# A decoder layer on one core: the opening of the cross attention in a new order, row measurements moved into the loop before it

## The chip, the cores and the metric

The kernel runs on one core of one Trainium2 chip. The metric is the device time of one execution in microseconds (us); a lower one is better. A difference of less than 0.2% (about 3 us) can hardly be told from no change here.

## The reference

One decoder layer on x of shape (16, 128, 512), float32, three blocks, each behind a layer norm and added to x:

```
x = x + linear_attention(layernorm(x))      # 32 heads of 64, relu on q and k, kv = k^T v, q kv / (q . sum k), Wo, bo
x = x + cross_attention(layernorm(x), ctx)  # 32 heads of 16; ctx (16, 128, 256) gives k and v
x = x + ffn(layernorm(x))                   # 4 bit weights, silu(gate) * up, down, RMS norm
```

The cross attention, for each of the 16 batches of 128 rows:

```
q = layernorm(x) @ Wq;  k, v = split(ctx @ Wkv)
q, k = rope(q, pos), rope(k, pos)           # two axes, 4 frequencies each
w = softmax(q k^T / sqrt(16));  out = (w v) @ Wout + bout
```

## The kernel before

All matrix products that must be exact to float32 are split: a high part rounded to the fast format, a low part with the rest, and three products high x high, high x low, low x high for each tile of 128 (matmul_split, L48). So each projection needs a high part (written by ScalarE as a rounding copy) and a low part (VectorE: the value minus its high part).

Every engine's queue is written out by hand in the order in which it is to run; engines wait for each other by counting semaphores, and a waiting instruction holds everything behind it on its engine. There is no planner.

The linear attention (linear_attention, L136) goes over 8 groups of 4 heads, and in each over 16 batches: one step is project_kv, k_by_v, numerator, turn_o and project_o on TensorE, with ScalarE copying out of PSUM, and on VectorE place_kv, divide, low_o and add_y. add_y adds a batch's 128 x 512 piece to x, so a row of x is final after the eighth group. Two groups are one pass of a loop; the loop runs three passes, and the first two groups stand ahead of it. Behind the loop the last steps are written out, mixed with the first work of the cross attention: it transposes the context (turn_ctx), normalises the first rows (variances on VectorE, one power on GpSimd, normalise on VectorE), transposes them (turn_x) and projects them (project_q, project_k).

The cross attention (CrossAttention, L628) handles one batch after another. For each: project q, k and v; copy them to rows (ScalarE); rotate (GpSimd, three instructions over 128 x 512, with the batch's tables in tables_now that VectorE copies there); fill the slots (fill_slots on VectorE: the high part twice by a rounding copy, the low part by a subtraction, 64 columns a head); transpose the slots in four pieces for q and four for k (turn_q, turn_k) through one PSUM bank, ps_s, with a copy by ScalarE after each; logits in four pieces c = 0 to 3; row maxima of each (VectorE, from PSUM, single buffer); the maxima transposed and brought by two DMAs into two rows of the query columns (place_max); the logits once more, transposed and with the maximum taken off (logits_t); exponential (ScalarE); weigh_values; turn_out; the scaling by the sums; turn_attn; project_out.

Step s of the loop (tensor_step, scalar_step, vector_step, pool_step) works on several batches at once: it finishes batch s-1, has the logits and maxima of batch s and s+1, turns the slots of s+1 and projects s+2. In a step a projection is cut at tiles of three products, and turns of slots stand between: q tile 0, turn_q(1), q tile 1, turn_k(1), q tiles 2 and 3.

The opening is what lies between the linear attention and the first loop step, s = 2: tensor_head, scalar_head and vector_head for batches 0 and 1, and then steps 0 and 1 of the ordinary shape. In it VectorE also measures all sixteen rows of x (bn_stats in row_statistics) in four parts, each followed by its variances and a power on GpSimd (BATCHES = 0, 2, 4, 10, 16), splits the low part of the output weight (output_weight_low), and has rounded the identity matrix at the end of the linear attention (round_identity). Wout is loaded once the last add_y is done, into the tile `more`.

## Time and profile before

| | us |
|---|---|
| median of 3 runs | 1555.79 (1554.65 to 1557.16) |
| the profiled execution, its own time | 1555.24 |
| its span, first to last instruction | 1553.4 |
| TensorE (PE) busy | 1512.4 (97%) |
| VectorE (DVE) busy | 829.5 (53%) |
| ScalarE (ACT) busy | 570.7 (37%) |
| GpSimd (POOL) busy | 512.8 (33%) |

The linear attention ends at 884.35 us of the span, the opening of the cross attention runs to 944.24, its loop and last steps to about 1200, and the feed forward to the end. A matmul's duration in the trace overlaps the next one's, so the distance between starts tells more than the duration.

### The profile page before, as it was taken

How to read it: one execution, taken by the hardware profiler on the slowest of the kernel's cores; microseconds unless marked ns; L12 is line 12 of the kernel's file. 1: busy time of each engine (PE TensorE's matmuls, PEld its weight loads, DVE VectorE, ACT ScalarE, POOL GpSimd, SP SyncE). 2: the span in 40 equal slices, each digit the busy share in tenths (PEclk: the TensorE clock that was granted, in tenths of full speed). 3: DMA queues.
4: the chain of work that ended last, by engine and by line, in shares of the span. 5: the costliest groups of instructions: out<-in, count | busy, mean ns of one | idle time of the engine just before them, and what ended most of it. 6: DMA issues, size and time to landing. Idle time of an engine off the chain costs nothing.

```text
span 1553.4 us, 25719 instructions
## 1 busy us (share of the span) xinstructions
PE 1512.4 (97%) x9310; PEld 1243.5 (80%) x9310; DVE 829.5 (53%) x1782; ACT 570.7 (37%) x1096; POOL 512.8 (33%) x367
## 2 busy tenths in 40 slices
PE   7999999999999999999999989999999989999998
PEld 5888888888888888888888867777777667888886
DVE  5543343334333333333333786666666798676767
ACT  4331222122112212121121355556556656444453
POOL 2431204004004012040040354444434768364643
PEclk9999999999999999999999979999999999999999
DMA  5110100101001001001000100000000000000001
GB/s 170 55 55 1 55 1 1 55 0 55 1 2 55 1 1 55 2 1 62 0 1 1 41 10 9 9 5 8 8 5 10 13 11 4 1 1 28 15 13 55
DMA packets 35327, 34.00 MB, mean 22 GB/s; under 512 B 12163, under 2 KB 27538, under 8 KB 35222
## 3 DMA queue, kind: packets, MB, share of 16 engines
q1 hardware_dynamic: 35222, 32.60, 6.4%
q8 instruction: 67, 1.10, 0.3%
q14 instruction: 38, 0.31, 0.1%
HBM read 27.87 MB, written 4.19 MB: 21 GB/s over the span
## 4 chain that ended last, share of the span: by engine, by line
PE 92%; DVE 4%; issue 2%; DMA 1%; ACT 1%; POOL 0%; SPq 0%; DVEq 0%; ACTq 0%; POOLq 0%
PE c_ps_g L2148 9%; PE a_kv_ps L50 8%; PE a_kv_ps L52 8%; PE a_kv_ps L51 8%; PE c_ps_y L2164 7%; PE a_q_ps L50 4%; PE a_q_ps L52 4%; PE a_q_ps L51 4%; PE a_last_ps L50 4%; PE a_last_ps L52 4%; PE a_last_ps L51 4%; PE a_kvm_ps L406 4%; PE a_num_ps L415 4%; PE b_ps_s L861 3%; PE b_ps_l L877 2%; PE b_ps_x L50 2%
## 5 line engine op out<-in xcount | busy, mean ns | idle before, releaser
L538 DVE COPY a_kv_diag<-a_kvm_ps 64x130 f32<-64x130 f32 x256 | 74.4, 291 | 480.3 <-PE a_kvm_ps L406 478.5
L2241 DVE SCALAR_TENSOR_TENSOR c_acc<-c_ps_g,c_gu_s,c_acc 128x512 f32<-128x512 f32 x264 | 191.6, 748 | 65.3 <-ACT c_acc L2215 34.2
L313 ACT ACTIVATE a_k_rows<-a_kv_ps 128x256 f32<-128x256 f32 x128 | 49.0, 383 | 401.4 <-PE a_kv_ps L52 401.4
L276 POOL TENSOR_TENSOR a_odd<-raw,ones 128x1024 fp32r<-128x1024 f32 (+1 forms) x12 | 29.2, 2471 | 270.6 <-PE a_last_ps L52 270.6
L561 DVE TENSOR_TENSOR x<-x,a_last_ps 128x512 f32<-128x512 f32 x128 | 87.9, 687 | 32.8 <-PE a_last_ps L52 32.4
L328 ACT ACTIVATE a_q_cols<-a_q_ps 128x512 f32<-128x512 f32 x64 | 38.1, 598 | 177.8 <-PE a_q_ps L52 177.8
L50 PE MATMUL a_kv_ps<-even,a_h_colsh 128*128 128x512 f32 x256 | 103.2, 403 | 0.0
L52 PE MATMUL a_kv_ps<-even,a_h_colsl 128*128 128x512 f32 x256 | 101.9, 398 | 0.0
L2148 PE MATMUL c_ps_g<-even,c_w_gu 128*128 128x512 f32 x288 | 92.8, 406 | 9.0 <-DVE c_acc L2241 2.9
L51 PE MATMUL a_kv_ps<-even,a_h_colsh 128*128 128x512 f32 x256 | 101.5, 396 | 0.0
L50 PE MATMUL a_kv_ps<-a_odd,a_h_colsh 128*128 128x512 f32 x256 | 100.1, 391 | 0.0
L52 PE MATMUL a_kv_ps<-a_odd,a_h_colsl 128*128 128x512 f32 x256 | 100.0, 390 | 0.0
L51 PE MATMUL a_kv_ps<-a_odd,a_h_colsh 128*128 128x512 f32 x256 | 99.7, 389 | 0.0
L276 POOL TENSOR_TENSOR even<-raw,ones 128x1024 fp32r<-128x1024 f32 (+1 forms) x9 | 21.9, 2463 | 232.4 <-PE a_last_ps L52 232.4
L1327 POOL TENSOR_TENSOR raw<-raw,b_tables_now 128x512 f32<-128x512 f32 x31 | 41.9, 1352 | 153.5 <-DVE b_tables_now L1174 129.0
L2248 POOL TENSOR_TENSOR c_acc<-c_acc 128x512 f32<-128x512 f32 x43 | 55.6, 1293 | 97.6 <-ACT c_acc L2220 90.2
L406 PEld LDWEIGHTS a_kvm_ps<-a_v_rows,a_k_rows 128*128 128x128 f32 x512 | 76.7, 189 | 10.6
L1208 DVE TENSOR_REDUCE b_row_max<-b_ps_l 128x8 f32<-128x1024 f32 x64 | 77.9, 1218 | 9.4 <-PE b_ps_l L877 9.4
L2215 ACT ACTIVATE c_acc<-c_ps_g,c_gu_s 128x512 f32<-128x512 f32 x88 | 59.8, 687 | 57.5 <-PE c_ps_g L2148 57.2
L415 PE MATMUL a_num_ps<-a_kv_diag,a_q_cols 128*128 128x130 f32 x512 | 78.2, 275 | 0.3 <-issue 0.3
L406 PE MATMUL a_kvm_ps<-a_v_rows,a_k_rows 128*128 128x130 f32 x512 | 77.9, 274 | 0.0
L2148 PEld LDWEIGHTS c_ps_g<-even,c_w_gu 128*128 128x128 f32 x288 | 52.6, 192 | 22.3 <-issue 4.7
(399 smaller groups left out, 3981.8 us busy)
## 6 DMA issues: line engine op xcount, KB each, us to landing
raw<-in_L_attn_Wk SPq DMA_DIRECT2D x8, 512.0 KB, 4.7
raw<-in_L_attn_Wv SPq DMA_DIRECT2D x8, 512.0 KB, 6.2
raw<-in_L_attn_Wq SPq DMA_DIRECT2D x8, 512.0 KB, 3.7
raw<-in_L_attn_Wo SPq DMA_DIRECT2D x8, 512.0 KB, 7.0
x<-in_x SPq DMA_DIRECT2D x3, 1024.0 KB, 11.1
out_x<-x SPq DMA_DIRECT2D x3, 1024.0 KB, 4.4
normed<-in_ctx SPq DMA_DIRECT2D x16, 128.0 KB, 2.0
raw<-in_L_xattn_Wq SPq DMA_DIRECT2D x1, 1024.0 KB, 5.4
```

The lines of the kernel that those rows point to most:

```text
L50: pe.matmul(out, stationary[0], moving[0], start=first, stop=False)
L51: pe.matmul(out, stationary[0], moving[1], start=False, stop=False)
L52: return pe.matmul(out, stationary[1], moving[0], start=False, stop=last)
L406: mm = pe.matmul(kvm_ps[:, j * 2 * AUG:(j + 1) * 2 * AUG], k_rows[p][:, j * P:(j + 1) * P], v_rows[p][:, 2 * j:2 * j + 2, :].rearrange("p ...
L415: mm = pe.matmul(num_ps[:, j * 2 * AUG:(j + 1) * 2 * AUG], q_cols[s // 4 % 2][:, j, s % 4 * P:(s % 4 + 1) * P], kv_diag[s % 2][:, j, :], s ...
L538: ins = dve.tensor_copy(kv_diag[p][at, :, AUG * e:AUG * (e + 1)], kvm_ps[at, 0:PAIRS * 2 * AUG].rearrange("p (j e) -> p j e", j=PAIRS) [:, ...
L561: dve.tensor_tensor(x[:, b, :], x[:, b, :], y_ps[:, :], ALU.add).then_inc(y_added, 1)
L1208: dve.tensor_reduce(self.row_max[:, :, 4 * c:4 * c + 4], self.ps_l[:, :, :].rearrange("p (r i) k -> p r i k", r=2), AX_X, ALU.max).then_in ...
L2148: mm = pe.matmul(self.psum("group", n, q), self.w_gu[c][:, a * self.KT + k, :], self.x_cols[tb % 2][s][:, k, :], start=s == 0, stop=s == 1)
L2164: mm = pe.matmul(self.ps_y[:, t, :], h[term // 2][:, t * P:(t + 1) * P], w[term % 2], start=c == 0 and term == 0, stop=c == self.C - 1 and ...
L2215: act.activation(self.acc[n % 2][:, a, :], self.psum("group", n, a), ACT.Copy, scale=self.gu_s[:, a, n % self.C, 0:1]).then_inc(self.first ...
L2241: dve.scalar_tensor_tensor(acc, self.psum("group", n, q), self.gu_s[:, a, n % self.C, k:k + 1], acc, ALU.mult, ALU.add).then_inc(self.summ ...
```

## The change

- VectorE measures rows 0 to 11 of x inside the linear loop, behind each add_y of the second group of a pass (measure_early; the last pass's measurements are those that count). Rows 12 to 15 are measured in step 1 (measure_last). There are two parts of variances and powers instead of four (BATCHES = 0, 12, 16).
- The slots' high parts of q of batch 0, k of batch 1 and q of batch 1 are written by ScalarE (slots_high); VectorE does their low parts only.
- The opening is written out in the heads: step 0 goes into them, and step 1 has a shape of its own. The key slots of batch 1 are turned into the halves of ps_t (turn_second_k, turn_second_q).
- Projections of q and out are issued by single products (product), so that turns of slots can stand between any two. In the loop: q products 0 to 2, turn_q(1), 3 to 7, turn_k(1), 8 to 11; out products 0 to 4, turn_k(3), 5 to 11.
- The output weight is loaded earlier, into its own place; its high part goes by ScalarE in two halves, its low part by GpSimd in two halves. The identity is rounded by GpSimd at the start. The exponential's table is loaded by ScalarE between two of the last steps of the linear attention. The biases of batches 0 to 3 and the second power come last in GpSimd's opening.

```diff
@@ linear attention, GpSimd, start
         pool.memset(attention.half_pi[:, :], math.pi / 2).then_inc(attention.half_pi_set, 1)
+        attention.round_identity(pool)
@@ linear attention, ScalarE, behind the loop
         high_o(TOTAL - 2, 0)
+        attention.load_exponential(act)
         attention.copy_k(act, 0)
@@ linear attention, VectorE, steps and behind the loop
                 add_y(n0 + s - 4, (s - 4) % NB)
+                if not first and s - 4 >= NB:
+                    attention.measure_early(dve, n0 + s - 4, s - 4 - NB)
...
-        dve.wait_ge(y_added, done(TOTAL - NB + 1))
         attention.variances(dve, 0)
...
-        attention.round_identity(dve)
@@ CrossAttention
+    def product(self, pe, out, stationary, moving, i):
+        k, a, b = i // 3, (0, 0, 1)[i % 3], (0, 1, 0)[i % 3]
+        return pe.matmul(out, stationary[a][:, k, :], moving[b][:, k, :], start=i == 0, stop=i == 3 * self.KT - 1)
...
+    def turn_second_q(self, pe, j):
+        pe.wait_ge(self.q_lo, done(1))
+        pe.wait_ge(self.q_cols_done, done(4 + j - 1))
+        if j == 1:
+            pe.wait_ge(self.max_copied, done(0))
+        self.turn_slots(pe, self.slots["q"][1], j).then_inc(self.q_turned, 1)
+
+    def turn_second_k(self, pe, j):
+        pe.wait_ge(self.k_lo, done(1))
+        pe.wait_ge(self.k_cols_done, done(4 + j - 2))
+        self.turn_slots(pe, self.slots["k"][1], j, self.first_bank("k", j)).then_inc(self.k_turned, 1)
...
@@ tensor_step
+        second = isinstance(s, int) and s == 1
-        if attend:
+        if attend and not second:
             self.logits(pe, s, p, 3)
...
+        if second:
+            pe.wait_ge(self.q_cols_done, done(4 * s + 3))
...
         if project:
-            self.project_q(pe, l, (0,))
+            self.project_q(pe, l, range(4, 6) if second else range(0, 3))
         if turn:
             self.turn_q(pe, m, o, 1)
         if project:
-            self.project_q(pe, l, (1,))
+            self.project_q(pe, l, range(6, 10) if second else range(3, 8))
         if turn:
             self.turn_k(pe, m, o, 1)
         if project:
-            self.project_q(pe, l, (2, 3))
+            self.project_q(pe, l, range(10, 12) if second else range(8, 12))
...
+        if second:
+            pe.wait_ge(self.wo_lo, 2)
         if finish:
-            self.project_out(pe, n, (0,))
+            self.project_out(pe, n, range(0, 5))
         if turn:
             self.turn_k(pe, m, o, 3)
         if finish:
-            self.project_out(pe, n, (1, 2, 3))
+            self.project_out(pe, n, range(5, 12))
@@ ScalarE and VectorE
+    def slots_high(self, act, which, m, p):
...
+        act.wait_ge(rotated, done(m))
+        act.activation(hi_at, rot.unsqueeze(2).to_broadcast([P, self.H, 2, HD]), ACT.Copy).then_inc(hi_done, 1)
...
+    def output_weight_low(self, pool, half):
+        at = slice(2 * half, 2 * half + 2)
+        pool.wait_ge(self.wo_hi, half + 1)
+        pool.tensor_tensor(self.wo[1][:, at, :], self.raw[2][:, at, :], self.wo[0][:, at, :].bitcast(F32), ALU.subtract)\
+            .then_inc(self.wo_lo, 1)
@@ SyncE
-            sp.wait_ge(self.linear_y_added, linear_over)
+            sp.wait_ge(self.linear_kv_done, linear_over)
             sp.dma_start(self.raw[2], self.Wout.rearrange("(k p) n -> p k n", p=P)).then_inc(self.w_in[2], 16)
@@ GpSimd
             self.rotate(pool, "k", 1)
-            invert(1)
-            self.rotate(pool, "q", 1)
             pool.wait_ge(self.linear_y_added, linear_over)
...
-            for l in range(2):
+            self.rotate(pool, "q", 1)
+            for which in "kq":
+                self.rotate(pool, which, 2)
+            for half in range(2):
+                self.output_weight_low(pool, half)
+            for which in "kq":
+                self.rotate(pool, which, 3)
+            for l in range(4):
                 self.add_bias(pool, l)
-            for l in range(2, 4):
-                self.pool_step(pool, l)
-                invert(l)
+            invert(1)
@@ tensor_head, behind turn_ctx(2)
         self.logits(pe, 0, 0, 0)
         self.turn_ctx(pe, 2, 0)
+        self.turn_x(pe, 2)
+        for j in range(2):
+            self.turn_second_k(pe, j)
         self.logits(pe, 0, 0, 1)
         self.project_k(pe, 2, 0)
         self.logits(pe, 0, 0, 2)
+        self.project_q(pe, 2, range(0, 6))
+        for j in range(2, 4):
+            self.turn_second_k(pe, j)
+        self.logits(pe, 0, 0, 3)
+        self.turn_second_q(pe, 0)
+        self.project_q(pe, 2, range(6, 12))
+        pe.wait_ge(self.const_set, self.CONSTS)
+        self.turn_max(pe, 0, True)
+        self.logits(pe, 1, 1, 0)
+        self.project_v(pe, 1, 1, 0, True)
+        self.turn_second_q(pe, 1)
+        self.project_v(pe, 1, 1, 1, True)
+        self.logits(pe, 1, 1, 1)
+        self.turn_second_q(pe, 2)
+        self.turn_ctx(pe, 3, 1)
+        self.turn_x(pe, 3)
+        self.logits_t(pe, 0, 0, 0)
+        self.logits(pe, 1, 1, 2)
+        self.turn_second_q(pe, 3)
+        self.project_k(pe, 3, 1)
+        self.logits_t(pe, 0, 0, 1)
+        self.logits(pe, 1, 1, 3)
+        pe.wait_ge(self.q_cols_done, done(3))
+        self.weigh_values(pe, 0, 0, 0)
@@ vector_head
-        self.fill_slots(dve, "q", 0, 0)
+        self.fill_slots(dve, "q", 0, 0, "scalar")
         self.x_low(dve, 1)
-        self.variances(dve, 1)
-        self.fill_slots(dve, "k", 1, 1)
+        self.normalise(dve, 2)
+        self.fill_slots(dve, "k", 1, 1, "scalar")
         self.maxima(dve, 0, 0)
-        self.normalise(dve, 2)
         self.ctx_low(dve, 2, 0)
+        self.x_low(dve, 2)
         self.maxima(dve, 0, 1)
-        self.fill_slots(dve, "q", 1, 1)
+        self.copy_tables(dve, 2)
+        self.normalise(dve, 3)
         self.maxima(dve, 0, 2)
+        self.fill_slots(dve, "q", 1, 1, "scalar")
+        self.maxima(dve, 0, 3)
...
@@ rows measured early
-    BATCHES = (0, 2, 4, 10, 16)
+    BATCHES, MEASURED = (0, 12, 16), 36
...
+    def measure_early(self, dve, n, b):
+        dve.wait_ge(self.linear_y_added, done(n))
+        dve.bn_stats(self.stats[:, b, :], self.x[:, b, :]).then_inc(self.stats_done, 1)
```

## Rows read from the trace of the kernel before

**Rows 1.** Busy time by stretch: length, each engine (instructions), granted clock, DMA share, GB/s.
```profile
884.35:901.16 16.81, 12.88 (x87) 10.19 (x86) 14.17 (x21) 9.48 (x15) 13.64 (x14) 0.87 0.28 101
901.16:919.81 18.65, 16.35 (x123) 12.84 (x123) 15.06 (x19) 9.21 (x16) 10.68 (x8) 0.75 0.01 4
919.81:944.24 24.43, 22.59 (x217) 17.61 (x217) 17.86 (x41) 12.60 (x21) 13.10 (x9) 0.93 0.03 8
...
965.08:985.90 20.82, 20.82 (x217) 16.41 (x217) 13.60 (x22) 12.61 (x21) 8.99 (x7) 1.00 0.03 10
```

**Rows 2.** The same view, one short stretch inside the opening.
```profile
897.00:900.00 3.00, 2.75 (x12) 1.72 (x11) 2.06 (x4) 0.60 (x2) 3.00 (x7) 0.50 0.00 0
```

**Rows 3.** TensorE in order of time, the opening: start, duration, line, [idle before <- releaser].
```profile
901.16 1.12 PE L877 MATMUL b_ps_l<-b_k_cols,b_q_cols 64*128 64x128 f32 x8 [1.42 <-DVE b_row_max L1208]
...
926.46 0.61 PE L877 MATMUL b_ps_l<-b_k_cols,b_q_cols 64*128 64x128 f32 x8
...
937.85 0.66 PE L927 MATMUL b_ps_x<-ident,b_attn 128*128 128x128 f32 x4 [1.83 <-DVE b_attn L1225]
...
944.17 0.66 PE L877 MATMUL b_ps_l<-b_k_cols,b_q_cols 64*128 64x128 f32 x8
```

**Rows 4.** VectorE in order of time, the opening.
```profile
886.83 1.66 DVE L1199 TENSOR_TENSOR b_q_slots<-raw,b_q_slots 128x512 fp32r<-128x512 f32 x1
...
891.40 0.69 DVE L1199 TENSOR_TENSOR b_k_slots<-raw,b_k_slots 128x512 fp32r<-128x512 f32 x1
...
899.79 1.23 DVE L1208 TENSOR_REDUCE b_row_max<-b_ps_l 128x8 f32<-128x1024 f32 x1 [0.91 <-PE b_ps_l L877]
...
922.81 0.51 DVE L1786 BATCH_NORM_AGGREGATE b_mean_var<-stats 128x2 f32<-128x6 f32 x6
...
933.65 0.70 DVE L1197 CAST b_k_slots<-raw 128x1024 fp32r<-128x1024 f32 x1 [2.53 <-POOL raw L1332]
```

**Rows 5.** VectorE in order of time, the linear attention's last steps.
```profile
862.01 0.59 DVE L538 COPY a_kv_diag<-a_kvm_ps 64x130 f32<-64x130 f32 x2 [2.50 <-PE a_kvm_ps L406]
...
869.30 0.69 DVE L561 TENSOR_TENSOR x<-x,a_last_ps 128x512 f32<-128x512 f32 x1
...
872.63 1.28 DVE L1778 BATCH_NORM_STATS2 stats<-x 128x6 f32<-128x512 f32 x2
...
875.38 0.54 DVE L1163 TENSOR_SCALAR b_normed<-x,b_mean_var,b_rstd 128x512 f32<-128x512 f32 x1
```

**Rows 6.** GpSimd's powers by shape, whole span: count | busy, mean ns | idle before.
```profile
L95 POOL TENSOR_TENSOR a_ln_rstd<-a_ln_var_eps,minus_half 128x4 f32<-128x4 f32 x3 | 3.0, 1012 | 41.9 <-DVE a_ln_var_eps L90 41.9
...
L95 POOL TENSOR_TENSOR a_ln_rstd<-a_ln_var_eps,minus_half 128x1 f32<-128x1 f32 x1 | 0.6, 560 | 3.4 <-DVE a_ln_var_eps L90 3.4
```

**Rows 7.** ScalarE in order of time, the output weight's high part.
```profile
894.20 1.90 ACT L1095 ACTIVATE b_woh<-b_more 128x2048 fp32r<-128x2048 f32 x1
```

**Rows 8.** The chain that ended last, around a transfer of maxima: start, us, what.
```profile
1220.21 0.16 ACT b_max_cols L1069
...
1221.44 2.28 DMA b_q_cols<-b_max_cols
```

**Rows 9.** TensorE in order of time, projection of q inside a loop step.
```profile
971.96 0.40 PE L52 MATMUL b_ps_x<-even,b_x_colsl 128*128 128x512 f32 x1
972.20 0.45 PE L861 MATMUL b_ps_s<-b_ident_r,b_q_slots 128*128 128x128 f32 x4
972.49 0.47 PE L50 MATMUL b_ps_x<-even,b_x_colsh 128*128 128x512 f32 x1
...
973.02 0.40 PE L52 MATMUL b_ps_x<-even,b_x_colsl 128*128 128x512 f32 x1
973.42 0.54 PE L861 MATMUL b_ps_s<-b_ident_r,b_k_slots 128*128 128x128 f32 x4
973.79 0.47 PE L50 MATMUL b_ps_x<-even,b_x_colsh 128*128 128x512 f32 x1
```

**Rows 10.** Waits in the loop steps, 944 to 1194: who for whom, sum, times, longest.
```profile
PEld b_ps_s L861 <- ACT b_q_cols L1054: 7.9, 20, 0.4
```

More of the change, by code:

```diff
@@ L498, in _ @@
         project_o(TOTAL - 2, 0, wo[1])
-        attention.project_q(pe, 0, range(4))
+        attention.project_q(pe, 0, range(12))
         attention.project_k(pe, 1, 1)
@@ L675, in __init__ @@
         self.wkv = [even[:, 2048 * (i + 2):2048 * (i + 3)].rearrange("p (k n) -> p k n", k=CT) for i in range(2)]
-        self.wo = [sb(f"wo{s}", [P, KT, D], F32R) for s in "hl"]
+        with nc.sbuf_tensor("b_wo_raw", [P, KT, D], F32) as wo_raw:
+            pass
+        self.wo = [sb(f"wo{s}", [P, KT, D], F32R) for s in "lh"][::-1]
         self.bias = sb("bias", [P, D], F32)
@@ L894, in logits_t @@
             pe.wait_ge(self.max_in, 32 * (b + 1))
+        if c == 0 and isinstance(b, int) and b == 0:
+            pe.wait_ge(self.k_cols_done, done(7))
         pe.wait_ge(self.exp_done, done(n - 1))
@@ L961, in tensor_step @@
             self.turn_k(pe, m, o, 0)
-        if finish:
+        if second:
+            self.project_q(pe, l, range(2, 4))
+        elif finish:
             self.turn_out(pe, n, 0)
@@ L1116, in scalar_step @@
             self.copy_q_cols(act, m, o, 0)
-        if project:
+        first = isinstance(s, int) and s == 1
+        if project and not first:
             self.x_high(act, l)
@@ L1120, in scalar_step @@
             self.copy_k_cols(act, m, o, 0)
-        if project:
+        if project and not first:
             self.copy_k(act, l)
@@ L1262, in vector_step @@
         project, turn, attend, finish = self.stages(s)
-        first, second = [isinstance(s, int) and s == i for i in range(2)]
+        second = isinstance(s, int) and s == 1
         over = not isinstance(s, int) or s >= 2
@@ L1285, in vector_step @@
         if second:
-            self.row_statistics(dve, 13, 16)
-            self.variances(dve, 3)
-        if project:
+            self.measure_last(dve, self.NB - 1, self.NB)
+            self.variances(dve, 1)
+        if project and not second:
             self.copy_tables(dve, l)
-        if first:
-            self.output_weight_low(dve)
         if turn:
@@ L1781, in variances @@
         first, last = self.BATCHES[i:i + 2]
-        if i < 2:
-            self.row_statistics(dve, first, last)
-        dve.wait_ge(self.stats_done, last)
+        dve.wait_ge(self.stats_done, self.MEASURED + last - (self.BATCHES[-2] if last == self.NB else last))
         for b in range(first, last):
```

158 lines of the change are left out of this document (89 added, 69 removed).

## The prediction

> **What bounds the kernel now.** I read the stretches first [rows 1]. A step of the cross attention in its loop takes 20.82 us and TensorE is busy for all of it, at clock 1.00: there only TensorE's own work and waits count. The opening, from the end of the linear attention at 884.35 to the first loop step at 944.24, is three stretches of 16.81, 18.65 and 24.43 us, 59.89 in all, with TensorE busy for 12.88 + 16.35 + 22.59 = 51.82 us. So it idles 8.1 us there. The granted clock is 0.87, 0.75 and 0.93 in them: with two levels that is 2 x 0.13 x 16.81 = 4.4, 9.3 and 3.4 us at half clock, 17.1 us together, and the short stretch shows it at 0.50 [rows 2]. If TensorE was busy through all of that, half of it, 8.6 us, is work stretched. The opening's work at full clock is thus 43.2 us or a little more (part of the low stretch was idle): I take 44. About 16 of the 59.89 us are to be had, and no more.
>
> Next, TensorE in order of time, to see where the idle time lies [rows 3]: 1.42 us for a row maximum at 901 (between two logits TensorE has only logits to do), 1.83 at 937.85 for the heads of batch 0. The last is a chain: VectorE sat 2.53 us for GpSimd's rotation of batch 3's keys [rows 4], which waited for the tables that VectorE copies behind its row statistics. VectorE is busy 14.17 + 15.06 + 17.86 = 47.1 of the 59.89 us [rows 1], a load that the loop step (13.60 of 20.82) doesn't have.
>
> **What the change takes off.** Twelve row measurements leave the opening at about 0.64 us each (two took 1.28 [rows 5]): 7.7 us of VectorE. The output weight's low half goes to GpSimd, the high parts of three slot fillings to ScalarE (0.7 to 1.5 us each), the identity's rounding to GpSimd at the kernel's start, where it stands long before anything needs it. VectorE is left with some 34 us in 48. These are off TensorE's path as such; what they buy is that maxima, low parts and normalised rows come on time. TensorE's order now puts transposes of batch 1's keys, batch 2's rows and single products between the logits, so that a maximum (1.23 us [rows 4]) has 1.3 to 2 us of other work over it. The keys of batch 1 are transposed into the two halves of ps_t, which is free until logits_t, and no longer alternate with the queries on ps_s, where each turn waits for the other's copy.
>
> **What the measurements cost inside the linear loop.** VectorE idles 2.50 us before each step's place_kv [rows 5]; a measurement is 0.64 and a wait on its own add. Twelve a pass, 36 in all, hidden: 0. If the cover were gone they would cost 36 x 0.64 = 23 us (a rival below).
>
> **The tail of the linear attention, where the change speaks against itself.** The last step has no projection behind it, so there the measurement of row 11 stands in front of place_kv: add at 869.30, done 869.99, place_kv 0.7 later, and with it divide, low_o and the next add. project_o of the third last step waits for that add: 0.7. Then variances: the two measurements go (1.28), twelve aggregations come instead of two (six took 0.51 [rows 4], so +0.8), and GpSimd's power is over 12 columns instead of 2. It took 0.56 us for one column and 1.01 for four [rows 6], 0.15 a column, so 2.2 for twelve against 0.70. Sum for the first normalised row (875.38 [rows 5]): 0.7 - 1.28 + 0.8 + 1.5 = +1.7, less what overlaps. Behind normalise on VectorE stand add_y, the tables, low_o and x_low; turn_x, project_o of the next step and project_q wait for them. I take +1.5 on the path; bounds 0.7 (all but the row add hidden) and 2. The linear attention ends at 885.85. The exponential's table load falls into ScalarE's idle time before copy_k: 0.
>
> **The opening in its new order**, walked queue by queue with durations of before, full clock. ScalarE's high part of batch 0's queries: no row has it; a copy of 2048 columns from SBUF took 1.90 [rows 7], so 1024 are between half of that, 0.95, and 1.90; I take 1.03, nearest to half plus a fixed start. It starts behind two copies of key columns, at 887.4; the low part ends 889.1 to 890.1, where before it ended 888.5. The first logits start about 894.2 (before some 892.9, so +1.3). From there:
> - logits c=3 of batch 0 at 901.3 (before 901.16 [rows 3]), but with turn_x(2), four key transposes and six products of project_q(2) already done, 3.1 us of work;
> - logits_t of batch 0 at 908.0. It waits for the maxima's transfer; copy_max ends 904.6. From a copy's end (1220.21 + 0.16) to the transfer's (1221.44 + 2.28) is 3.35 us [rows 8], so 908.0, when TensorE comes: no stall, or 0.3. Behind this wait on TensorE stand logits c=2 and all of batch 1;
> - logits c=0 of batch 2 at 917.4 (before 926.46 [rows 3]), with four products of project_q(3) done;
> - GpSimd: the two halves of the output weight stand in front of batch 3's rotation, 908.4 to 913.4; the rotation, 914 to 918, is then needed by 920.5: hidden. project_out comes at 928.6, the weight is 15 us early (its load no longer waits for the last add). The four biases and the second power come last, to 931; add_output(0) at 932 and normalise(5) at 939 wait for them: hidden;
> - the first loop step at 932.1 (before 944.17 [rows 3]).
> That is 46.2 us after 885.85, 2.2 more than the work. ScalarE has 19.8 us of work in the 27 of the head: fed, not the bound. Waits on ScalarE for a rotation (slots of k1, q1) hold back the copies of columns that TensorE needs 2 us later. Where VectorE meets GpSimd the low part took 1.66 instead of 0.69 [rows 4]. GpSimd rotates almost without a break here, and three places of the walk have no slack for it (low part of q0 0.9, tables behind rotation q1 0.9, slots k2 in front of the maximum of batch 1's c=1 1.6): 0 to 3.4. I take 1.4: two of the six low parts before took the long time, and GpSimd rests less now. Opening: 47.6 us, end 933.5, **gain 10.7**; bounds 12.1 and 8.7.
>
> The Trainium skill, "SBUF — State Buffer", section "SBUF: two separate sides", says why: VectorE and GpSimd share a port pair that one instruction holds to its end, also against a VectorE instruction with two SBUF inputs, while ScalarE has its own. The trace agrees as far as 1.66 against 0.69 goes [rows 4]. By that rule every low part that starts under a GpSimd instruction waits for its end, which is the first rival's 1548; by the share of the rows it is 1.4.
>
> **The loop: single products.** In a step turn_k(1) stands three products behind turn_q(1) and waits for ScalarE's copy of the same bank. Product to turn takes 0.24 for turn_q (971.96 to 972.20) but 0.40 for turn_k (973.02 to 973.42), and what follows comes after 0.37 instead of 0.29 [rows 9]: 0.24 lost of a 0.4 us wait of the weight load. There are 20 such waits, 7.9 us [rows 10], here and at project_out. At the same ratio TensorE loses 7.9 x 0.6 = 4.7 in the twelve steps. With five products between (two more, 0.47 us) the copy is done. Behind it logits c=1 have four products over the key copy instead of six, 0.93 us against some 0.9 of need: just enough. **Gain 4.2**, bounds 0 (if that copy becomes the wait) and 4.7.
>
> **Sum.** 10.7 (tail's 1.5 included) + 4.2 = 14.9. The profiled execution took 1555.24 us (span 1553.4 and 1.8 around it): 1540.3. The runs' median lies 0.55 above it: **1541**. Beyond 944 nothing changes; TensorE is the bound there and the shift is carried to the end. What a measurement can tell from no change is 0.2%, 3.1 us.
>
> **Rivals.**
> - *VectorE and GpSimd collide throughout.* Nine VectorE ops on SBUF stand in the walk (low parts, normalise 2 and 3, slots k2, q2). If each loses 0.97 on the path, 8.7 instead of 1.4: 1541 + 7.3 = **1548**. For: GpSimd hardly rests. Against: TensorE has other work over most of them. 0.14.
> - *The clock falls again.* It fell near 896, behind waits for maxima, and stayed down for 13.7 us (4.4 + 9.3). One such stretch over dense work costs half, 6.9: **1548**. For: the tail now has two gaps of 0.9 us in 6. Against: the gap of 1.83 at 937 [rows 3] did not bring it down. 0.11.
> - *The waits only move*: rotation, slots, transposition and copy follow each other anyway and set the opening's length. Then 59.9 stays, the tail costs 1.5 and the loop gives 1 to 4: **1553 to 1556**. Against: before, TensorE's waits were mostly short ones for VectorE. 0.08.
> - *Slower: the measurements hold the linear loop.* If a measurement with its waits takes longer than the 2.50 us that VectorE has, place_kv and numerator are late and the excess is paid 36 times; an excess as long as the measurement itself, 0.64, is 23 us: 1541 + 23 = **1564**. Against: 0.64 is a quarter of the room. 0.05.
>
> **Chances.** Forecast 0.62, alone 1537 to 1545 (12.1 + 4.7 and 8.7 + 1.5, with 0.3 of scatter). Faster: 0.62 + 0.14 + 0.11 and a little of the third, 0.88; within 0.2%: 0.07; slower 0.05. Range 1536.5 to 1550: from all bounds at their best to both 1548 cases, with something for their meeting.
>
> **What the profile after would show.** Right: first loop step between 931 and 936; clock 1.00 in the opening; the first normalised row at 877; a loop step of 20.4 to 20.5. Wrong: a low clock in the opening, low parts of 1.66 in front of TensorE's waits, place_kv late in the linear steps, or a loop step still 20.8. The prediction fails most easily by waits of the walk that I have not seen: each is a serial chain over four engines.

## The result and the profile after

The changed kernel takes 1541.12 us (median of 4 runs, 1537.62 to 1542.0) beside 1555.22 us (4 runs, 1553.99 to 1557.16): a ratio of 0.9893, 95% interval 0.9874 to 0.9911. The forecast was 1541 us. The profiled execution took 1540.38 us, its span is 1538.4, 15.0 us under the span of before. Where these 15.0 us come from, cut at five events that both traces have (the last k_by_v product of the linear attention, the first transposed slots, the first loop step, the end of the twelve steps, the end):

| stretch | before | after | gain | forecast |
|---|---|---|---|---|
| to the last k_by_v product | 869.11 | 866.41 | +2.70 | 0 |
| tail of the linear attention | 15.24 | 16.55 | -1.31 | -1.5 |
| opening | 59.82 | 49.43 | +10.39 | +12.2 |
| twelve loop steps | 249.88 | 244.77 | +5.11 | +4.2 |
| last heads and feed forward | 359.35 | 361.24 | -1.89 | 0 |
| sum | 1553.4 | 1538.4 | +15.00 | +14.9 |

The total is right to 0.1 us, and that is partly luck: two terms that were forecast at nothing are 2.70 and -1.89 us, and the opening is 1.8 short of its term. The same kernel, run again later, gave 1542.07 us (6 runs).

The busy time of the whole span, then the stretches of tail, opening and first loop step. Columns as in [rows 1]:

```profile
PE 1502.7 (98%) x9310; PEld 1241.5 (81%) x9310; DVE 842.6 (55%) x1799; ACT 575.5 (37%) x1100; POOL 518.9 (34%) x368
...
866.41:882.96 16.55, 14.91 (x75) 11.58 (x74) 12.72 (x41) 5.47 (x11) 6.30 (x4) 1.00 0.23 86
...
898.22:905.43 7.21, 7.04 (x56) 5.43 (x55) 5.29 (x6) 4.81 (x10) 6.09 (x5) 1.00 0.02 5
905.43:911.60 6.17, 4.67 (x29) 3.68 (x28) 5.82 (x7) 2.33 (x5) 5.35 (x3) 0.72 0.08 24
911.60:917.69 6.09, 5.96 (x82) 4.42 (x82) 5.41 (x10) 4.23 (x6) 3.41 (x3) 1.00 0.00 1
917.69:932.39 14.70, 14.49 (x154) 11.34 (x152) 10.95 (x18) 8.77 (x14) 10.00 (x9) 1.00 0.02 4
932.39:952.77 20.38, 20.38 (x216) 16.52 (x215) 13.81 (x22) 12.73 (x21) 10.27 (x8) 1.00 0.04 10
```

Beside [rows 1]: the three stretches at 0.87, 0.75 and 0.93 are gone, TensorE works nearly without a break at clock 1.00, but for one stretch, 905.43 to 911.60, at 0.72 and with 1.5 us idle. The opening as a whole, before and after:

```profile
884.35:944.17 59.82, 51.75 (x423) 40.56 (x421) 47.04 (x79) 31.29 (x51) 37.41 (x30) 0.86 0.09 33
```
```profile
882.96:932.39 49.43, 46.81 (x424) 37.20 (x422) 37.81 (x53) 32.36 (x53) 36.12 (x30) 0.97 0.03 8
```

For the same products TensorE idles 8.07 us before and 2.62 after, and is busy for 51.75 and 46.81 us. So of the 10.39 us some 5.4 are idle time, and 4.9 are products that took longer before, where the clock was lower (0.86 against 0.97). Which part of the change brings them is not parted: the new order of TensorE's queue, the row measurements moved out and the output weight on GpSimd come together in every kernel here; only ScalarE's high parts are taken back by a run below.

TensorE and VectorE around the stretch at 0.72, in order of time:

```profile
907.60 1.06 PE L895 MATMUL b_ps_l<-b_k_cols,b_q_cols 64*128 64x128 f32 x8 [1.50 <-DVE b_row_max L1256]
...
911.60 0.66 PE L918 MATMUL b_ps_t<-b_q_cols,b_k_cols 64*128 64x128 f32 x8
...
932.39 0.66 PE L895 MATMUL b_ps_l<-b_k_cols,b_q_cols 64*128 64x128 f32 x8
```
```profile
903.06 1.58 DVE L1245 CAST b_k_slots<-raw 128x1024 fp32r<-128x1024 f32 x1
904.67 1.65 DVE L1247 TENSOR_TENSOR b_k_slots<-raw,b_k_slots 128x512 fp32r<-128x512 f32 x1
906.24 1.21 DVE L1256 TENSOR_REDUCE b_row_max<-b_ps_l 128x8 f32<-128x1024 f32 x1
```

TensorE waits 1.50 us for batch 1's second maximum. That maximum starts at 906.24, though its logits had been there since 904.4 (eight products from 903.70), because VectorE fills batch 2's key slots first: 1.58 and 1.65 us, where [rows 4] has 0.69 for the low part and 0.70 for the copy when nothing is in the way. This is the third of the walk's three places without slack, and in [rows 3] the like wait was 1.42 us with the clock down. Here too the products after the wait are slow: eight small ones took 1.06 us, others of the same form 0.66.

GpSimd's rotation and VectorE's other low parts in the opening:

```profile
884.90 1.30 POOL L1365 TENSOR_TENSOR raw<-raw,b_tables_now 128x512 f32<-128x512 f32 x1
...
902.80 1.28 POOL L1365 TENSOR_TENSOR raw<-raw,b_tables_now 128x512 f32<-128x512 f32 x1
904.17 1.60 POOL L1369 TENSOR_TENSOR raw<-raw 128x512 f32<-128x512 f32 x1
```
```profile
885.52 1.23 DVE L1247 TENSOR_TENSOR b_q_slots<-raw,b_q_slots 128x512 fp32r<-128x512 f32 x1 [1.45 <-ACT b_q_slots L1232]
...
889.44 0.69 DVE L1247 TENSOR_TENSOR b_k_slots<-raw,b_k_slots 128x512 fp32r<-128x512 f32 x1 [1.26 <-ACT b_k_slots L1232]
```

The low part at 904.67 ends at 906.32, 0.55 us after the GpSimd instruction that it started under (904.17 + 1.60 = 905.77). The copy at 903.06 ends 0.56 after the one at 902.80, the low part at 885.52 ends 0.55 after the one at 884.90. With no GpSimd instruction running (889.44) it takes 0.69. So each of these three, which start under an instruction of GpSimd, ends 0.55 to 0.56 us after that one's end.

The Trainium skill, "SBUF — State Buffer", section "SBUF: two separate sides", has the rule that a VectorE instruction with two SBUF inputs, or one in its two-port mode, can't run beside a GpSimd instruction that reads SBUF: whichever starts first holds the shared ports to its end. This trace agrees for the two low parts, which have two SBUF inputs, and the copy at 903.06 was held in the same way.

### The profile page after: what moved, and what is told of

Its sections match the earlier page's. It is cut to its first block, busy times and chain, and to the rows that moved or that the text cites. A ratio compares the mean times of both kernels' runs of the same rounds, so it can differ in the third digit from the quotient of the medians.

```text
span 1538.4 us, 25741 instructions
## 1 busy us (share of the span) xinstructions
PE 1502.7 (98%) x9310; PEld 1241.5 (81%) x9310; DVE 842.6 (55%) x1799; ACT 575.5 (37%) x1100; POOL 518.9 (34%) x368
## 4 chain that ended last, share of the span: by engine, by line
PE 93%; DVE 4%; issue 1%; DMA 1%; ACT 1%; POOL 0%; SPq 0%; DVEq 0%; ACTq 0%
PE c_ps_g L2244 10%; PE a_kv_ps L50 8%; PE a_kv_ps L52 8%; PE a_kv_ps L51 8%; PE c_ps_y L2260 7%; PE b_ps_x L822 6%; PE a_q_ps L50 4%; PE a_q_ps L52 4%; PE a_q_ps L51 4%; PE a_last_ps L50 4%; PE a_last_ps L52 4%; PE a_last_ps L51 4%; PE a_kvm_ps L408 4%; PE a_num_ps L417 4%; PE b_ps_s L879 3%; PE b_ps_t L918 2%
```

## Experiments: the two terms that were forecast at nothing

Up to the last k_by_v product the change touches none of TensorE's instructions, and in the feed forward no instruction at all, but it allocates the identity for transposes and four small tiles before the linear attention's tiles, which shifts all later tiles, those of the linear attention and of the feed forward among them. First, the kernel before once more; second, the kernel before with that alone:

```
-        self.mean_var = sb("mean_var", [P, NB, 2], F32)
-        self.var_eps = sb("var_eps", [P, NB], F32)
-        self.rstd = sb("rstd", [P, NB], F32)
...
-        self.ident_r = sb("ident_r", [P, P], F32R)
...
-        self.table_touch = sb("table_touch", [P, 1], F32)
...
-                 sb("turns", [P, NB, 2, 4], F32), sb("tables", [P, NB, 2, 2, 4, 2], F32),
+                 sb("turns", [P, NB, 2, 4], F32), sb("tables", [P, NB, 2, 2, 4, 2], F32), sb("ident_r", [P, P], F32R),
+                 sb("mean_var", [P, NB, 2], F32), sb("var_eps", [P, NB], F32), sb("rstd", [P, NB], F32),
+                 sb("table_touch", [P, 1], F32),
```

> The kernel before once more, unchanged, with its profile. In the two traces so far the linear attention up to its last k_by_v is 2.7 us shorter after the change (869.11 against 866.41) and the feed forward 1.9 us longer (359.4 against 361.2), which no step of the prediction has. Theory 1, the tiles' places: both come from the addresses, which the change shifts; then this run gives 869 and 359.4 again, within 0.3. Theory 2, variation between executions: then this run differs from the first by 1 to 3 us in these stretches.

> The kernel before, with nothing but the small tiles (rounded identity, means, variances, powers, the table touch) moved to the place in memory that the change gives them, so that later tiles shift as after the change. Theory of the tiles' places: linear attention 2.7 us shorter, feed forward 1.9 longer, a loop step of the cross attention some 0.15 shorter (its products start 0.230 apart after, 0.234 before); in all -2.5 us. Rival, variation between executions: 0, a loop step of 20.82.

TensorE in order of time: the last k_by_v product in the kernel before again, and in the one with only the tiles moved; of the latter also two starts of a down projection in the feed forward, one block apart, and the same two in the changed kernel and in the kernel before:

```profile
868.74 0.61 PE L406 MATMUL a_kvm_ps<-a_v_rows,a_k_rows 128*128 128x130 f32 x4
```
```profile
865.70 0.61 PE L406 MATMUL a_kvm_ps<-a_v_rows,a_k_rows 128*128 128x130 f32 x4
...
1414.06 0.63 PE L2160 MATMUL c_ps_y<-even,c_h_cols0h 128*128 128x512 f32 x2
...
1487.72 0.63 PE L2160 MATMUL c_ps_y<-even,c_h_cols1h 128*128 128x512 f32 x2
```
```profile
1398.40 0.63 PE L2260 MATMUL c_ps_y<-even,c_h_cols0h 128*128 128x512 f32 x2
...
1472.07 0.63 PE L2260 MATMUL c_ps_y<-even,c_h_cols1h 128*128 128x512 f32 x2
```
```profile
1415.18 0.62 PE L2164 MATMUL c_ps_y<-even,c_h_cols0h 128*128 128x512 f32 x2
...
1487.32 0.62 PE L2164 MATMUL c_ps_y<-even,c_h_cols1h 128*128 128x512 f32 x2
```

Two k_by_v products sixteen steps apart, in the third pass of the loop: in the kernel before, with only the tiles moved, and in the changed kernel:

```profile
669.66 0.61 PE L406 MATMUL a_kvm_ps<-a_v_rows,a_k_rows 128*128 128x130 f32 x4
...
776.87 0.61 PE L406 MATMUL a_kvm_ps<-a_v_rows,a_k_rows 128*128 128x130 f32 x4
```
```profile
667.03 0.61 PE L406 MATMUL a_kvm_ps<-a_v_rows,a_k_rows 128*128 128x130 f32 x4
...
773.42 0.61 PE L406 MATMUL a_kvm_ps<-a_v_rows,a_k_rows 128*128 128x130 f32 x4
```
```profile
667.75 0.61 PE L408 MATMUL a_kvm_ps<-a_v_rows,a_k_rows 128*128 128x130 f32 x4
...
774.14 0.61 PE L408 MATMUL a_kvm_ps<-a_v_rows,a_k_rows 128*128 128x130 f32 x4
```

With the tiles at their old places the last product of the linear attention starts at 868.7 to 870.0 (three executions, the kernel of the next section among them), at the new ones at 865.4 to 867.6 (ten executions, all kernels here but the one that fills VectorE). Inside a pass the two don't overlap at all: these sixteen steps take 107.2 us in all three executions at the old places and 106.39 in all eleven at the new ones. And from one down projection to the next it is 72.14 us in the kernel before, 73.66 with the tiles moved, 73.67 in the changed kernel; one block earlier 72.11, 72.64 and 72.63. So both unforeseen terms come with the places of the tiles, not with the execution: about 3 us gained in the linear attention, about 2 us given back in these two blocks alone.

For the whole last stretch the first theory missed: the kernel before once more has 361.1 us there, not 359.4, since it lost time at the head of the feed forward, with a granted clock of 0.83 over 30 us. The kernel with only the tiles moved lost some 4 us there (0.77), the changed kernel in neither of its two profiles, one of its variants below again (0.83).

As a time the move gains nothing: 1558.77 us (12 runs) beside 1555.42 (22 runs), ratio 1.0017 [1.0005, 1.0029], where 2.5 us less were expected. Its runs had a lower granted clock, 0.987 in the median beside 0.992, so this time doesn't price the places alone. Why a product is slower or faster by the place of a tile, no run here shows.

## Experiments: single products

The kernel before with the projections of the loop and the tail as single products, in the changed kernel's portions, and the changed kernel with whole tiles (three products each) in the loop:

```
-            self.project_q(pe, l, (1,))
+            self.project_q(pe, l, range(3, 8))
...
-            self.project_q(pe, l, (2, 3))
+            self.project_q(pe, l, range(8, 12))
...
-            self.project_out(pe, n, (0,))
+            self.project_out(pe, n, range(0, 5))
...
-            self.project_out(pe, n, (1, 2, 3))
+            self.project_out(pe, n, range(5, 12))
```
```
-            self.project_q(pe, l, range(6, 10) if second else range(3, 8))
+            self.project_q(pe, l, range(6, 10) if second else range(3, 6))
...
-            self.project_q(pe, l, range(10, 12) if second else range(8, 12))
+            self.project_q(pe, l, range(10, 12) if second else range(6, 12))
...
-            self.project_out(pe, n, range(0, 5))
+            self.project_out(pe, n, range(0, 3))
...
-            self.project_out(pe, n, range(5, 12))
+            self.project_out(pe, n, range(3, 12))
```

> The kernel before with the single products alone, in the loop of the cross attention (turns two products later), opening and all else as before. Theory: the wait for ScalarE's copy goes, a loop step falls from 20.82 to about 20.45, -4.2 us over twelve steps (-3 if part of the 0.43 measured after the change is the tiles' places). Rival: the loop step is shorter for another reason (the places alone, or VectorE's lighter load) and this gives less than 1 us.

> The changed kernel with whole tiles again in the loop (turn_k after three products of its projection), all else as changed. Theory: the loop step goes back to 20.7 to 20.8, +3 to +5 us, opening unchanged. Rival, places alone: the loop step stays at 20.4, 0 us.

1549.69 us (11 runs), ratio 0.9962 [0.9949, 0.9975], and 1545.37 us (6 runs), 0.9927 [0.9908, 0.9946]. The loop step, from the first turn of the context's rows to the twelfth over eleven: before 20.84 us, single products alone 20.44, the changed kernel 20.41, whole tiles again 20.78. So the edit gives 0.40 by the one pair and 0.37 by the other, 4.4 to 4.8 us in twelve steps; the remaining 0.03 to 0.07 a step is that of the tiles' places (the kernel with only these: 20.77). And the wait of [rows 10] is there with the same three numbers with whole tiles, and gone in both kernels with single products; the weight loads' waits, from 925 to the end of the loop, in the changed kernel with whole tiles:

```profile
PEld b_ps_s L879 <- ACT b_q_cols L1082: 7.9, 20, 0.4
```

Mechanism and size are shown: 4.2 was forecast, from the ratio of 0.24 us lost to 0.4 waited [rows 9].

## Experiments: the measurements inside the linear loop

Rows 0 to 10 measured three times, and seven times (6 in place of the 2), in each of the three passes; the additional ones go to places that nothing reads:

```
         dve.bn_stats(self.stats[:, b, :], self.x[:, b, :]).then_inc(self.stats_done, 1)
+        for i in range(2 if b < 11 else 0):
+            dve.bn_stats(self.stats[:, 12 + i, :], self.x[:, b, :])
```

> The changed kernel with each row of x that is measured inside the linear loop measured three times (rows 0 to 10; the two more go to places that nothing reads). Theory 1 (the measurement is hidden in VectorE's idle time, 2.3 us of each step left with one): two more are 1.2 to 1.4 us, still under that, span 1538.4 us +-1. Theory 2 (the cover is thinner than the idle time, since the last copy to the diagonal and the division are waited for): 0.5 us or more for each of 11 steps, span 1544 us or more.

> The same with seven measurements of each row. Theory 1: six more are 3.7 to 4.1 us, 1.4 to 1.8 us over the idle time of a step, so after one or two steps that use up the slack the linear loop's last 11 steps go at VectorE's pace: 10 to 18 us more, span 1548 to 1557 us; this is the price had the cover not been there. Theory 2 (VectorE may lag by many steps before TensorE waits): span 1538 to 1541 us.

Spans 1541.3 and 1553.1 us. The last k_by_v product starts at 865.57 with three and at 874.86 with seven measurements, beside 866.41. VectorE's copy to the diagonal, in order of time, in the changed kernel, with three and with seven:

```profile
862.09 0.69 DVE L1872 BATCH_NORM_STATS2 stats<-x 128x6 f32<-128x512 f32 x1
864.55 0.59 DVE L540 COPY a_kv_diag<-a_kvm_ps 64x130 f32<-64x130 f32 x2 [1.77 <-PE a_kvm_ps L408]
```
```profile
863.71 0.60 DVE L540 COPY a_kv_diag<-a_kvm_ps 64x130 f32<-64x130 f32 x2 [0.58 <-PE a_kvm_ps L408]
```
```profile
867.57 0.58 DVE L540 COPY a_kv_diag<-a_kvm_ps 64x130 f32<-64x130 f32 x2
...
874.14 0.58 DVE L540 COPY a_kv_diag<-a_kvm_ps 64x130 f32<-64x130 f32 x2
```

The idle time in front of it falls from 2.50 [rows 5] to 1.77, then 0.58, then nothing: with seven, VectorE needs 6.57 us a step (867.57 to 874.14). Even so TensorE's k_by_v products keep their distances inside a pass, 5.25 us and 10.69 for every fourth, just as in the kernel that has only the tiles moved and measures nothing there. That is 6.61 on average: VectorE falls behind in the short steps and catches up in the long one. TensorE pays at the end of each pass instead: the last step takes 15.06, 14.74 and 5.72 us in the three passes, where the changed kernel has 11.78, 12.25 and 2.50. In the third it waits for the copy to the diagonal:

```profile
PE a_kvm_ps L408 <- DVE a_kv_diag L540: 3.1, 1, 3.1
```

This is 9.0 us, and the first product came 0.5 earlier: the 8.45 us of the last one. One measurement costs nothing, two more cost nothing in the linear attention (865.57), and six do. Theory 1 of the seven holds in the total, with 8.5 us in the loop where it gave 10 to 18, but the steps don't go at VectorE's pace as it said; the rival of 1564 us is out. Most of the rest of the 14.7 us is tail (17.91 in place of 16.55) and opening (53.28 in place of 49.43), where the clock was low for longer. The kernel with three measurements has such an opening too (53.28; below), and by it a span outside both of its theories.

## Experiments: the tail

The aggregation in three parts, four rows first, and row 11 no longer measured in front of the last copy to the diagonal:

```
-                if not first and s - 4 >= NB:
+                if not first and NB <= s - 4 < NB + 11:
                     attention.measure_early(dve, n0 + s - 4, s - 4 - NB)
-    BATCHES, MEASURED = (0, 12, 16), 36
+    BATCHES, MEASURED = (0, 4, 11, 16), 33
...
         self.fill_slots(dve, "k", 1, 1, "scalar")
+        self.variances(dve, 1)
```

> The changed kernel with the aggregation in three parts, 4 rows first (power over 4 columns in place of 12), and row 11 measured in the tail in place of in front of the last copy to the diagonal. Theory 1 (the prediction's three terms of the tail): power 2.27 us to 0.7 to 1.5, aggregations 0.91 to 0.3, row 11's 0.69 gone from its place, so the first normalised row comes 2 to 3 us earlier and TensorE's waits in the tail (0.85, 0.35 and 0.24 us) go: tail 16.55 us to 15.1 to 15.7, 1540 us. Theory 2 (the tail is held by TensorE's own work, 14.91 of 16.55 us, and by the two copies that the linear attention makes): tail 16.3 to 16.6, 1541 us, nothing to be measured; and the later aggregation on the 5 and 11 rows may cost the opening up to 1 us.

1539.01 us (4 runs) beside 1556.67 (9 runs), 0.9882 [0.9863, 0.99]. In the changed kernel, the aggregation, the power and the first normalised row; then the aggregation and the row in this one, and the stretches of the tail and of the opening's middle:

```profile
870.56 0.91 DVE L1882 BATCH_NORM_AGGREGATE mean_var<-stats 128x2 f32<-128x6 f32 x12
```
```profile
871.75 2.27 POOL L1457 TENSOR_TENSOR rstd<-var_eps,minus_half 128x12 f32<-128x12 f32 x1 [5.62 <-DVE var_eps L1884]
```
```profile
874.06 0.55 DVE L1200 TENSOR_SCALAR b_normed<-x,mean_var,rstd 128x512 f32<-128x512 f32 x1 [1.32 <-POOL rstd L1457]
```

```profile
868.92 0.37 DVE L1883 BATCH_NORM_AGGREGATE mean_var<-stats 128x2 f32<-128x6 f32 x4
...
870.63 0.55 DVE L1199 TENSOR_SCALAR b_normed<-x,mean_var,rstd 128x512 f32<-128x512 f32 x1
```
```profile
865.39:880.31 14.92, 14.64 (x76) 11.73 (x75) 12.74 (x32) 5.37 (x11) 4.83 (x4) 1.00 0.27 97
902.60:908.30 5.70, 4.19 (x31) 3.11 (x32) 5.70 (x6) 2.60 (x5) 5.62 (x4) 0.84 0.08 23
908.30:917.28 8.98, 8.98 (x80) 7.00 (x80) 7.80 (x18) 4.14 (x6) 5.39 (x4) 0.53 0.01 3
```

The aggregation takes 0.37 us where twelve took 0.91, the first normalised row comes 5.24 us after the last k_by_v product (865.39) where it came 7.65 after it in the changed kernel, and TensorE's wait of 0.85 us for it is gone. The tail is 14.92 us, 1.63 shorter, and TensorE had idled 1.64 us in it: theory 1, whose 15.1 to 15.7 it even undercuts. Taken together, the three terms of the prediction (row 11, the aggregations, the power over twelve columns) are thus what the tail costs; they were not parted. In this profile the opening gives the gain back (51.67 us in place of 49.43): the wait for the maximum is the same 1.50 us, but TensorE stays at 0.53 for the next 9 us. As a time, 0.9882 can't be told from the changed kernel's 0.9893.

## Experiments: the wait in the opening

Batch 2's key slots moved behind batch 1's maxima:

```
         self.maxima(dve, 1, 0)
-        self.fill_slots(dve, "k", 2, 0)
         self.maxima(dve, 1, 1)
         self.ctx_low(dve, 3, 1)
         self.x_low(dve, 3)
         self.maxima(dve, 1, 2)
+        self.fill_slots(dve, "k", 2, 0)
         self.fill_slots(dve, "q", 2, 0)
```

> The changed kernel with one step moved: batch 2's key slots of VectorE behind the last of batch 1's maxima, no longer in front of the second. Theory 1 (the prediction's place without slack): the 1.50 us that TensorE waits at 907.60 us for the maximum goes, and with it the stretch at half clock that follows it (6.17 us at 0.72, some 1.7 us): the opening is 1.5 to 3.2 us shorter, 1538 to 1539.6 us, 0.9875 to 0.9885 of before. Theory 2 (a wait moves only): the turn of those slots comes to wait instead, or the clock falls at another place; opening 49.4 us as before and 1541 us.

1542.71 us (5 runs), 0.9905 [0.9889, 0.9921]. Theory 2 is right: no time is gained, and the wait has moved. The wait at 907 is gone and the stretch 905.43 to 911.60 has clock 1.00, but TensorE now waits elsewhere:

```profile
PE b_ps_o L929 <- DVE b_attn L1273: 1.8, 1, 1.8
PE b_ps_s L879 <- issue: 1.6, 1, 1.6
```

The turn of batch 2's queries is 1.58 us late, since VectorE still has both fillings to do, then the heads of batch 0 are; behind this second wait, at 918.8 us, the clock falls, with 0.76 in the stretch from 916 to 923. The opening is 50.67 us. VectorE's queue is nearly full there (5.82 of 6.17 us in the changed kernel's stretch from 905.43), and its order only says who waits. So the next kernel takes work out of it: the high parts of these two fillings by ScalarE, beside the changed kernel unchanged, the changed kernel with all three of ScalarE's high parts back on VectorE, and one with everything that had helped (row 11 measured at the head's start, where VectorE waited):

```
         self.copy_max(act, 0)
+        self.slots_high(act, "k", 2, 0)
...
         self.exponential(act, 0, 0)
+        self.slots_high(act, "q", 2, 0)
...
-        self.fill_slots(dve, "k", 2, 0)
+        self.fill_slots(dve, "k", 2, 0, "scalar")
...
-        self.fill_slots(dve, "q", 2, 0)
+        self.fill_slots(dve, "q", 2, 0, "scalar")
```

> The changed kernel itself, beside the three that follow. Theory 1 (the 1.50 us that TensorE waits at 907.6 us for a maximum stands in every execution, and what the half clock behind it costs differs between executions): the wait is there again, 1.4 to 1.6 us, with 2 to 9 us at half clock behind it; 1540 to 1543 us. Theory 2 (the clock fall has its own place, whatever waits): the same 3.4 us at half clock in every execution.

> The changed kernel with the high parts of batch 2's key and query slots by ScalarE too (its idle 1.46 us at 901.6 us and 2.2 us at 907.2 us hold them), so that VectorE keeps only the low parts between batch 1's maxima. Theory 1 (VectorE's 3.23 us for the key slots between two maxima are what the maximum waits for, and its next 2.26 us for the query slots what the query's turn waits for): neither the wait at 907.6 us nor the 1.58 us before the query's turn that moving the key slots alone brought; no stretch at half clock; opening 49.4 us to 45.5 to 47.5, 1537 to 1539 us, 0.5 to 0.3% under the changed kernel. Theory 2 (what comes behind is as late anyway): opening 48.5 to 50 us, 1540 to 1542 us.

> The changed kernel with the three high parts that ScalarE makes (query 0, key 1, query 1) back on VectorE, as a copy of 0.69 to 1.58 us each. Theory 1 (ScalarE's part is worth its price, as the prediction took it): VectorE's chain of maxima becomes later by one or two of the three copies, opening 0.7 to 2 us longer, 1542 to 1543.5 us. Theory 2 (for query 0 and key 1 VectorE waits for ScalarE 1.45 us and more, and its own copy would be done earlier): opening as long or up to 0.5 us shorter, 1540.5 to 1541.5 us.

> The changed kernel with batch 2's slots as in the run before the last (high parts by ScalarE), the aggregation in three parts, and row 11 measured where VectorE waited 1.66 us for the first query's slots, not in front of the last copy to the diagonal. If both theories 1 hold, the gains add: tail 16.55 us to 14.9 (measured with the three parts), opening to 45.5 to 47.5 us: 1535 to 1537.5 us, 0.9865 to 0.988 of before, 0.25 to 0.4% under the changed kernel. If the opening's gain was only that of its TensorE waits moving on: 1539 us.

| kernel | us (runs) | ratio to before, 95% | tail | opening |
|---|---|---|---|---|
| the changed kernel | 1542.07 (6) | 0.9905 [0.9884, 0.9926] | 16.54 | 49.42 |
| two more high parts by ScalarE | 1537.77 (5) | 0.9881 [0.986, 0.9902] | 16.57 | 46.28 |
| all high parts on VectorE | 1542.6 (6) | 0.9908 [0.9889, 0.9927] | 16.63 | 51.08 |
| both, with three aggregations | 1536.38 (5) | 0.9874 [0.9853, 0.9896] | 14.89 | 46.04 |

VectorE with the two high parts moved, and the stretches from the second maximum on; then the last kernel's tail and the start of its opening:

```profile
901.43 1.23 DVE L1258 TENSOR_REDUCE b_row_max<-b_ps_l 128x8 f32<-128x1024 f32 x1 [1.06 <-PE b_ps_l L895]
902.58 1.58 DVE L1249 TENSOR_TENSOR b_k_slots<-raw,b_k_slots 128x512 fp32r<-128x512 f32 x1
904.09 1.21 DVE L1258 TENSOR_REDUCE b_row_max<-b_ps_l 128x8 f32<-128x1024 f32 x1
```
```profile
904.92:908.00 3.08, 3.08 (x29) 2.46 (x28) 2.95 (x5) 3.08 (x6) 3.00 (x3) 1.00 0.17 51
908.00:914.05 6.05, 5.92 (x81) 4.38 (x82) 5.18 (x12) 4.28 (x7) 5.79 (x4) 1.00 0.00 0
914.05:928.75 14.70, 14.50 (x154) 11.32 (x152) 10.25 (x16) 8.76 (x14) 10.21 (x9) 1.00 0.01 4
```
```profile
865.69:880.58 14.89, 14.60 (x76) 11.72 (x75) 12.74 (x32) 5.37 (x11) 4.83 (x4) 1.00 0.26 92
880.58:888.48 7.90, 7.56 (x55) 6.49 (x53) 5.32 (x17) 6.44 (x12) 5.46 (x8) 1.00 0.00 0
```

The low part still meets the rotation (1.58 us), but the maximum now starts at 904.09, and TensorE doesn't wait. There is no stretch under clock 1.00, and the opening is 46.28 us: what the prediction's walk gave without collisions, 46.2. Theory 1 holds. The runs of this kernel, 1536.7 to 1539.0, lie all under those of the changed one beside them, 1539.9 to 1544.9, and so do the last kernel's, 1533.7 to 1538.4, though the changed kernel's first four runs reach down to 1537.6. The last kernel is the fastest here, 0.37% under the changed one (1536.38 / 1542.07). Its gains add in the profile (1.6 us of tail, 3.4 of opening).

The three high parts that the change gave to ScalarE are worth 1.65 us of opening in the profile (51.08 beside 49.43; TensorE waits 0.9 us twice for query slots and 1.7 for the heads). The time doesn't show it: 1542.6 beside 1542.07.

In the changed kernel's second profile the wait and the clock behind it are the same as in the first (opening 49.42, 0.72 in the same stretch), and with whole tiles nearly so (0.75). In other kernels with that 1.50 us wait the low clock lasts longer: at two levels, 2 x 0.16 x 5.70 + 2 x 0.47 x 8.98 = 10.3 us with the three aggregations, beside 2 x 0.28 x 6.17 = 3.5 here. With three measurements a row the clock was 0.58 over 16.15 us (904.58 to 920.73), with seven 0.67 over 20.50 (913.00 to 933.50): 13.6 and 13.5 us at half clock, and both openings 53.28. So the same idle time cost 1.7 us of TensorE's work or less in three profiles and over 5 in three others. Neither theory in the run of the changed kernel holds as it stands. Its two executions agree in the length, as the second said; but the fall goes with the wait, which is against the second: it is gone where that wait is (46.28) and stands behind the new wait where that moved. That the length differs between executions of one kernel, as the first said, only the kernel before shows, with 0.57 over 895 to 911 us in one and 0.68 in the other.

## Why the prediction was right, and which steps were not

Three of the four signs of being right came true (first loop step at 932.39, the first normalised row at 874.06 us in a trace that is 2.70 us early by then, a loop step of 20.41), and two of the four signs of being wrong: a low clock in the opening, and a low part of 1.65 us in front of a wait of TensorE.

- **The walk of the opening** was right in its order and, up to the transposed logits of batch 0, in its times: 22.5 us after the linear attention's end where the walk had 22.1 (905.43 - 882.96; 908.0 - 885.85). From batch 2's logits to the loop it was exact too: 14.70 us (917.69 to 932.39), 14.7 forecast. Between the two it was 2.9 us too short (12.26, 9.4 forecast). ScalarE's high part, 1.03 us in the walk, took 1.06.
- **"Three places of the walk have no slack"; "I take 1.4".** The right mechanism, mis-sized. The third of them, slots k2 in front of the maximum of batch 1, is the wait of 1.50 us (1.6 forecast); the first is a wait of TensorE of 0.56 us for the query's slots; the second didn't reach TensorE. That is 2.1, and the clock that fell behind the wait took 1.7 more: 49.43 where 47.6 was forecast. Taking 1.4 "by the share of the rows" was the wrong way of weighing: whether a low part waits is not a share but is settled by whether GpSimd is running when it starts.
- **Rival "VectorE and GpSimd collide throughout".** By the rule of the Trainium skill that the prediction cites this gave 1548. The rule holds for each of these low parts, the consequence did not: of seven low parts of the opening four met a GpSimd instruction (1.23, 0.83, 1.65 and 1.67 us), three did not (0.69), and only two of the four stood in TensorE's way.
- **Rival "the clock falls again".** It did, behind one wait, but for 3.5 us at half clock and not 13.7. The tail's gaps, named in its favour as two of 0.9 us, measured 0.85 and 0.35 and did not bring it: the tail has 1.00 throughout.
- **The tail, +1.5.** 1.31 measured; the power over twelve columns took 2.27 us, 2.2 forecast. Its three causes are confirmed together by the kernel that removes them; their shares are not.
- **The measurements, 0.** Right, with room for two more.
- **Single products, 4.2.** 4.4 to 4.8 by the two kernels that isolate them, the upper bound rather than the middle: five products cover the whole wait.
- **"Beyond 944 nothing changes", and nothing before the tail.** This step failed, though it did not cost the forecast: +2.70, -1.89 and some 0.4 to 0.8 in the loop come with the places of the tiles, the first two give or take 2 us from one execution to the next. The working took the moved allocations as no edit at all.
- **The sums.** The opening's work at full clock was taken as 44 us; in the opening of 46.28 us, which has no low clock, TensorE is busy for 45.2. The lower ends of forecast and range, 1537 and 1536.5, lie under what the prediction's own bounds give (1555.8 - 12.1 - 4.7 = 1539.0, and 0.8 less with the tail at 0.7). Before, two of seven low parts of the opening took the long time, not two of six.

The forecast's 1541.0 stands on 14.9 us; the terms that it names gave 14.2 (10.39 - 1.31 + 5.11), some 0.4 to 0.8 of it from the places in the loop, and the two unforeseen stretches gave the other 0.8. In the changed kernel's second profile the named terms come out the same to 0.03 us each (10.40, -1.30 and 5.08), the two others as 1.55 and -4.03: there the sum is 11.7. So the named terms are the prediction's merit, and the agreement to 0.1 us is not.

## What to carry to other kernels

Where a full engine's queue makes another wait, a new order only chooses who waits (50.67 us in place of 49.43); moving two copies to an engine with idle time took the wait away (46.28). When walking a schedule, look up for each VectorE instruction on SBUF whether the walk has GpSimd busy at its start, and add the rest of that instruction, instead of spreading an average. A wait of TensorE can cost more than its length (1.50 us cost another 1.5 to 6.8 here, by the low clock behind it). And treat a moved allocation as an edit that needs its own run.

## What the runs showed of the hardware that was not expected

- Allocating a few small tiles earlier, which shifts the tiles of every stage, changed TensorE's pace: 3 us less in 866, in ten executions of nine kernels at these places, and 1.5 us more in a block of 72 us. What it is in the places stays open.
- A wait of 1.50 us before the same products was followed by a low clock in all six profiles that have it, some 3 us at half clock in three of them, 10 in one and 13 to 14 in two. Longer waits were not always: 1.83 us before [rows 3] had clock 1.00 behind it. Which waits bring the clock down, and for how long, stays open.
- A low part that starts under a GpSimd instruction ends 0.54 to 0.56 us after that instruction's end, in all four cases of the changed kernel's opening (a normalised row, 0.54 us alone, ended 0.28 after): regular enough for a walk to use it.
